# Loading and composing layer 1's weights first, and layer 0's from packed copies

## What was changed

1. The loads change places: four chunks of layer 1, then four of layer 0, then the remaining 256 columns of layer 1 (`w1_rest_in`), then the tokens. The labels are read from SBUF in three portions (2, 8 and 6 registers) ahead of the gathers that use them, instead of 16 at once.
2. PE composes layer 1's row blocks 0 and 1 before layer 0. Chunk 0 of it is multiplied in plain float32 from the tile as it was loaded (8 records); chunks 1 to 3 are three-pass as before, and their HIGH and LOW parts are made in two pieces, columns 392 to 904 first, then 0 to 392. The parts of chunk 0 are still made, as later fills need them.
3. Layer 0's weight chunks are copied into a new tile `w0_packed`, where the 128 weights of one (k, c) lie together; ACT copies c = 0, 1 and DVE c = 2, 3. `multiply_w0` reads that tile.
4. The bias matmuls become a fill of their own after `score0(0, 1)`; `multiply_w1(2, 0)` stands before `score0(0, 0)`, `multiply_w1(2, 1)` behind `turn_u0`, `multiply_lora_b1` on both sides of `turn_gated0`. ACT, DVE and POOL follow this order, and the fills are numbered anew.

All weight loads but the experts' now stand before the wait for the labels. The diff, cut; of what is removed, most stands in the code above:

```diff
+        w0_packed = sb("w0_packed", [P, KC, KC, P])
...
-        F_M0, F_M0_G0 = 0, 1
-        F_M1 = ((2, 3), (4, 5), (6, 7), (10, 11))
+        F_M1 = ((2, 0), (3, 1), (6, 8), (11, 12))
+        F_M0, F_M0_LAST, F_G0 = 4, 5, 7
+        F_G1 = 9
+        BANK_OF = (5, 7, 4, 6, 1, 3, 4, 0, 5, 4, 5, 6, 7)
+        M1_LOW_AT = ((3, 1), (4, 2), (5, 6), (7, 8))
...
+            load_cat1_w1(0)
+            sp.dma_start(labels_n[0:1, :, :], labels.rearrange("(a l) b -> a l b", a=1)).then_inc(labels_in, 16)
+            for k in range(1, KC):
+                load_cat1_w1(k)
             for k in range(KC):
                 sp.dma_start(w0_cat0_n[:, k, :], w0_cat0[:, k, :]).then_inc(w0_cat0_in[k], 16)
+            sp.dma_start(cat1_w1_n[:, :, NFIRST:NW], cat1_w1[:, :, NFIRST:NW]).then_inc(w1_rest_in, 16)
             load_x(0)
...
+            for b, label in enumerate(named(0, 0, 2, L0 - 1)):
+                gather_a0(b, label)
...
             def multiply_w0(k):
                 side0 = w0_cat0_n[:, k, D:D + SIDE]
+                pe.wait_ge(w0_low_packed, k + 1)
+                for c in range(KC):
+                    if c == KC // 2:
+                        pe.wait_ge(w0_high_packed, k + 1)
+                    last_one = c == KC - 1
+                    bank = banks[BANK_OF[F_M0_LAST if last_one else F_M0]]
+                    at = 0 if last_one else c * SIDE
+                    last = pe.matmul(bank[:, at:at + SIDE], w0_packed[:, k, c, :], side0,
+                                     start=k == 0 and at == 0, stop=k == KC - 1, skip_group_check=True)
+                    if k == KC - 1 and c >= KC - 2:
                         last.then_inc(prep_filled, 1)
+            def multiply_bias0():
+                bank = banks[BANK_OF[F_G0]]
+                for j in range(KC):
+                    last = pe.matmul(bank[0:U0, 0:SIDE], w0_cat0_n[:, j, D + SIDE:D + SIDE + U0],
+                                     w0_cat0_n[:, j, D:D + SIDE], start=j == 0, stop=j == KC - 1, skip_group_check=True)
+                last.then_inc(prep_filled, 1)
             def multiply_first_w1(k):
+                if k == 0:
+                    pe.wait_ge(cat1_w1_in[0], 16)
+                    for n, (a, b) in reversed(tuple(enumerate(BLOCKS))):
+                        for c in range(FIRST):
+                            at = NCAT + c * P
+                            pe.matmul(banks[BANK_OF[F_M1[c][n]]][:, 0:b - a], cat1_w1_n[:, 0, at:at + P],
+                                      cat1_w1_n[:, 0, a:b], start=True, stop=False, skip_group_check=True)
+                    return
+                for piece, n in enumerate((1, 0)):
+                    pe.wait_ge(cat1_w1_low, 2 * (k - 1) + piece + 1)
+                    for c in range(FIRST):
+                        multiply_w1(c, n, range(k, k + 1))
...
             for k in range(KC):
+                multiply_first_w1(k)
+            for k in range(KC):
                 multiply_w0(k)
-            multiply_first_w1(0)
+            pe.wait_ge(cat1_w1_low, W1_LOW_ALL)
+            multiply_w1(2, 0)
             pe.wait_ge(m0_copied, 1)
             score0(0, 0)
             score0(0, 1)
-            multiply_first_w1(1)
+            multiply_bias0()
             pe.wait_ge(const_step, 6)
             turn_u0(0, 0)
             turn_u0(0, 1)
-            multiply_first_w1(2)
+            multiply_w1(2, 1)
+            pe.wait_ge(*high_of(F_G0))
             adapt0(0, 0)
             adapt0(0, 1)
-            multiply_first_w1(3)
-            pe.wait_ge(cat1_w1_low, KC + 1)
-            multiply_w1(2, 0, range(KC - 1))
+            multiply_lora_b1(0)
             turn_gated0(0, 0)
             turn_gated0(0, 1)
-            multiply_w1(2, 0, range(KC - 1, KC))
-            multiply_w1(2, 1)
+            multiply_lora_b1(1)
             pe.wait_ge(exp_b0_low, 1)
             ffn0(0)
-            multiply_lora_b1(0)
-            multiply_lora_b1(1)
-
-            pe.wait_ge(*low_of(F_M1[2][1]))
+            multiply_w1(3, 0)
+
+            pe.wait_ge(*low_of(F_G1 + 1))
             side1(0, 0, range(KC - 1))
-            multiply_w1(3, 0)
             multiply_w1(3, 1)
...
+            def high_first(k, a, b):
                 act.wait_ge(cat1_w1_in[k], 16)
+                copy(cat1_w1_s[HIGH][:, k, a:b], cat1_w1_n[:, k, a:b]).then_inc(cat1_w1_high, 1)
+
+            def pack_w0(k):
+                act.wait_ge(w0_cat0_in[k], 16)
+                copy(w0_packed[:, k, 0:KC // 2, :],
+                     w0_cat0_n[:, k, 0:D].rearrange("p (d c) -> p c d", c=KC)[:, 0:KC // 2, :]).then_inc(w0_low_packed, 1)
+
+            high_first(0, 0, NFIRST)
+            for k in range(1, KC):
+                high_first(k, NB, NFIRST)
+                high_first(k, 0, NB)
+            for k in range(KC):
+                pack_w0(k)
+            act.wait_ge(w1_rest_in, 16)
+            copy(cat1_w1_s[HIGH][:, :, NFIRST:NW], cat1_w1_n[:, :, NFIRST:NW]).then_inc(cat1_w1_high, 1)
+            high_m1(0, 1)
+            high_m1(1, 1)
+            high_m1(0, 0)
+            high_m1(1, 0)
...
+            def pack_w0(k):
+                dve.wait_ge(w0_cat0_in[k], 16)
+                dve.tensor_copy(w0_packed[:, k, KC // 2:KC, :],
+                                w0_cat0_n[:, k, 0:D].rearrange("p (d c) -> p c d", c=KC)[:, KC // 2:KC, :]
+                                ).then_inc(w0_high_packed, 1)
+
+            for k in range(1, KC):
+                low_w1(2 * k - 1, k, NB, NFIRST)
+                low_w1(2 * k, k, 0, NB)
+            pack_w0(0)
             low_w1(0, 0, 0, NFIRST)
-            dve.wait_ge(*high_of(F_M0_G0))
+            for k in range(1, KC):
+                pack_w0(k)
+            dve.wait_ge(const_step, 6)
+            sum_m1(0, 1)
+            sum_m1(1, 1)
+            sum_m1(0, 0)
+            sum_m1(1, 0)
+            low_w1(2 * KC - 1, slice(0, KC), NFIRST, NW)
```

More of the change, by code:

```diff
@@ L151, in adaln_ffn_kernel @@
         x_loaded = [sem(f"x_loaded_{i}") for i in range(2)]
+        w0_low_packed, w0_high_packed = (sem(n) for n in ("w0_low_packed", "w0_high_packed"))
         w0_cat0_in = [sem(f"w0_cat0_in_{k}") for k in range(KC)]
@@ L211, in load_cat1_w1, with named, gather_a0 @@
                 sp.dma_start(cat1_w1_n[:, k, 0:NFIRST], cat1_w1[:, k, 0:NFIRST]).then_inc(cat1_w1_in[k], 16)
+            def named(row, a, b, most):
+                _, values = nc.values_load_multi_w_load_instructions(
+                    labels_n[0:1, row, a:b], engines=(mybir.EngineType.SP,), min_val=0, max_val=most)
+                return values
+            def gather_a0(b, label):
+                sp.dma_start(lora_a0_g[:, b:b + 1, :, :],
+                             lora_a0[bass.ds(label, 1)].rearrange("a p c r -> p a c r")
+                             ).then_inc(a0_gathered[b // 2], 16)
@@ L233, in _ @@
[L233 to L237, removed]
+            for b, label in enumerate(named(0, 0, 2, L0 - 1)):
+                gather_a0(b, label)
             sp.dma_start(exp_b_n[:, :, :], exp_b).then_inc(exp_b_in, 16)
-            for b in range(B):
+            for b, label in enumerate(named(1, 0, B, L1 - 1)):
                 sp.dma_start(lora1_g[:, b:b + 1, :, :, :],
-                             lora1[bass.ds(named1[b], 1)].rearrange("a p m c r -> p a m c r")
+                             lora1[bass.ds(label, 1)].rearrange("a p m c r -> p a m c r")
@@ L242, in _ @@
                              ).then_inc(lora1_gathered, 16)
             load_x(1)
-            for b in range(2, B):
-                gather_a0(b)
+            for b, label in enumerate(named(0, 2, B, L0 - 1)):
+                gather_a0(b + 2, label)
             sp.dma_start(b_base_all[:, :], b_base.rearrange("(a n) -> a n", a=1).to_broadcast([P, D])).then_inc(b_base_in, 16)
@@ L317, in low_m1 @@
                 low(m1[LOW], m1_f[:, c % 2, a:b], m1[HIGH]).then_inc(m1_low, 1)
+            low_m1(0, 1)
+            low_m1(1, 1)
             place_a0(0, 0)
             place_a0(1, 1)
+            low_m1(0, 0)
+            low_m1(1, 0)
             pool.wait_ge(exp_b0_high, 1)
@@ L378, in multiply_w0 @@
             def multiply_w0(k):
-                pe.wait_ge(w0_cat0_in[k], 16)
                 side0 = w0_cat0_n[:, k, D:D + SIDE]
[L383 to L395, removed]
-                        last.then_inc(prep_filled, 1)
@@ L398, in multiply_first_w1 @@
-            def multiply_first_w1(k):
[L400 to L403, removed]
+                pe.wait_ge(w0_low_packed, k + 1)
[8 more added lines that the diff above has]
+                    if k == KC - 1 and c >= KC - 2:
+                        last.then_inc(prep_filled, 1)
@@ L674, in _ @@
[L674 to L685, removed]
+            filled(F_M0_LAST)
@@ L686, in _ @@
+            copy(m0[0][:, KC - 1, 0:SIDE], banks[BANK_OF[F_M0_LAST]][:, 0:SIDE]).then_inc(prep_high, 1)
             act.wait_ge(exp_b_in, 16)
```

(39 more changed lines are left out.)

28 lines of the change are left out of this document (3 added, 25 removed).

## The computation

```python
# layer 0
c = x @ weight.T + bias + 0.5 * (x @ lora_A[label0[b]]) @ lora_B.T      # rank 32
logits = c @ route_w.T                                                  # 8 experts, best 1
x = x + sum_e gate[e] * (c @ A[e].T) @ Bw[e].T                          # rank 16
# layer 1
c = x @ W + (x @ lora_A[label1[b]]) @ lora_B[label1[b]]                 # rank 16
logits = c @ W_router.T                                                 # 8 experts, best 2, softmax
x = x + c @ W_base.T + b_base + 2 * sum_e w[e] * (c @ A[e].T) @ B[e].T
```

## Where the time went without the edit

| | |
|---|---|
| median of 3 runs | 97.14 us (97.13 to 97.64) |
| the profiled execution | 97.27 us |
| its span, first to last instruction | 95.2 us |
| PE busy | 86.7 us, 91% |
| DVE busy | 53.5 us, 56% |
| ACT busy | 29.9 us, 31% |
| POOL busy | 23.1 us, 24% |
| first matmul | 3.92 us after the span's start |
| chain of waits, share of PE | 75% |

### One profiled run, no edit

The page is one execution under the profiler, slowest core; times in us unless marked ns, Lnnn a source line. Parts: engine busy times, 40 slices in busy tenths (PEclk is TensorE's granted clock), DMA queues, the critical chain, the costliest instruction groups (busy, mean ns, idle before and its releaser), DMA issues.

```text
span 95.2 us, 1667 instructions
## 1 busy us (share of the span) xinstructions
PE 86.7 (91%) x576; PEld 83.4 (88%) x576; DVE 53.5 (56%) x187; ACT 29.9 (31%) x86; POOL 23.1 (24%) x47
## 2 busy tenths in 40 slices
PE   0399999999999999998999999999999999998950
PEld 0399999999989999996899999999999999997830
DVE  0000438448679643118659648659648689653880
ACT  5001454472547512332205230405230305222110
POOL 7992020029656822704000100400010200000000
PEclk9999999999999999999999999999999999999996
DMA  2989599996400639600001803020002002000036
GB/s 32 303 302 413 199 264 359 359 304 169 103 0 0 220 95 222 109 0 3 0 0 34 292 8 111 6 77 33 0 0 110 7 34 76 0 0 3 0 116 214
DMA packets 7018, 10.90 MB, mean 114 GB/s; under 512 B 738, under 2 KB 4322, under 8 KB 7010
## 3 DMA queue, kind: packets, MB, share of 16 engines
q1 hardware_dynamic: 7010, 10.80, 36.7%
HBM read 7.70 MB, written 2.10 MB: 103 GB/s over the span
## 4 chain that ended last, share of the span: by engine, by line
PE 75%; DVE 13%; DMA 3%; ACT 3%; issue 1%; DVEq 0%
PE acc L356 42%; PE layer L424 10%; PE layer L388 6%; PE layer L356 3%; DMA w_cat_n<-in_w_cat_dram 3%; PE bank_x_u L356 2%; PE bank_gated L388 2%; PE bank_x_u L348 2%; PE layer L348 2%; PE layer L434 1%; DVE m_f L769 1%; PE acc L488 1%; DVE gated L780 1%; DVE lora_b_s L744 1%; DVE gated L823 1%
## 5 line engine op out<-in xcount | busy, mean ns | idle before, releaser
L356 PE MATMUL acc<-m_b,x_t 128*128 128x408 f32 x84 | 18.0, 357 | 0.0
L356 PE MATMUL acc<-cat_w_s 128*128 128x392 f32 (+1 forms) x96 | 15.6, 315 | 0.0
L356 PEld LDWEIGHTS acc<-m_b,x_t 128*128 128x128 f32 x84 | 15.0, 188 | 0.3 <-issue 0.2
L356 PEld LDWEIGHTS acc<-cat_w_s 128*128 128x128 f32 x96 | 14.7, 189 | 0.2 <-issue 0.2
L744 DVE TENSOR_TENSOR cat_w_s<-cat_w_n,cat_w_s 128x904 fp32r<-128x904 f32 (+1 forms) x5 | 5.6, 1125 | 13.5 <-ACT cat_w_s L621 13.5
L356 PE MATMUL acc<-m_a,x_t 128*128 128x256 f32 x84 | 12.2, 285 | 0.0
L356 PEld LDWEIGHTS acc<-m_a,x_t 128*128 128x128 f32 x84 | 11.2, 190 | 0.1
L424 PE MATMUL layer<-m,x_t 128*128 128x168 f32 x64 | 10.3, 306 | 0.0
L388 PE MATMUL layer<-w_cat_n 128*128 128x136 f32 x24 | 6.5, 422 | 3.9 <-DMA w_cat_n<-in_w_cat_dram 3.9
L304 POOL CAST m_b<-lora_g 128x64 fp32r<-128x64 f32 x8 | 2.4, 294 | 31.1 <-PE acc L356 31.1
L388 PEld LDWEIGHTS layer<-w_cat_n 128*128 128x128 f32 x24 | 6.0, 329 | 3.9 <-DMA w_cat_n<-in_w_cat_dram 3.9
(11 more groups left out here) (97 smaller groups left out, 136.8 us busy)
## 6 DMA issues: line engine op xcount, KB each, us to landing
x_t<-in_x_turned_dram SPq DMA_DIRECT2D x4, 512.0 KB, 4.6
cat_w_n<-in_cat_w_dram SPq DMA_DIRECT2D x4, 452.0 KB, 5.3
out_dram<-y SPq DMA_DIRECT2D x7, 256.0 KB, 2.0
w_cat_n<-in_w_cat_dram SPq DMA_DIRECT2D x4, 340.5 KB, 4.2
g_stack<-g SPq DMA_DIRECT2D x3, 196.0 KB, 3.3
lora_a_g<-in_lora_a_dram SPq DMA_DIRECT2D x8, 64.0 KB, 2.6
cat_w_n<-in_cat_w_dram SPq DMA_DIRECT2D x1, 512.0 KB, 7.0
exp_b_n<-in_exp_b_dram SPq DMA_DIRECT2D x1, 512.0 KB, 7.6
```

The lines of the kernel that those rows point to most:

```text
L356: last = pe.matmul(dst, left[a], right[b], start=start and n == 0, stop=stop and n == 2, skip_group_check=True)
```

## Measured

Change in run time: -1.5%.

| | before | changed |
|---|---|---|
| median | 97.39 us (97.13 to 97.8, 4 runs) | 95.73 us (95.18 to 96.31, 4 runs) |
| profiled execution, its span | 97.27, 95.2 us | 96.31, 94.3 us |
| ratio of the times | | 0.985 (95%: 0.981 to 0.988) |

The account below looks back on a forecast made before the run. PE, busy 91%, bounds the kernel; only its opening changes. Start +0.4, chunk 0 +2.3, layer-0 weights -4.05, old wait -0.3, new waits +0.1 give -1.55; counted forward -1.7; taken -1.65: 95.5 us, range 94.6 to 96.8.

Parts of the forecast that it names:

- Start +0.4: PE's first load grows from 340.5 to 452 KB, so PE starts at 4.3 instead of 3.9: plus 0.4 us.
- Layer-0 weights -4.05: Layer 0's 32 records, with packed weights, go at 0.115 each: 3.7 us instead of 7.75, minus 4.05.
- Chunk 0, 4.25, and three chunks at 1.78: Layer 1's opening: fp32 chunk 0 takes 4.25 us, mostly at half clock, plus 2.3; three more chunks end at 13.9.
- No idle PE before 17.6: In the opening, until layer 0's weights end at 17.6, PE shows no idle over 0.3 us.
- The packing copies: Eight new copies on ACT and DVE, 0.3 to 0.6 us each, start about 10.1, covered before PE wants them at 13.9.
- The order behind it, -0.3 +0.1: After layer 0's weights: the 0.3 us wait on lora_b's low part goes; new waits, at ffn0's gated low part, add 0.1.
- The sum: All terms up to score0(1, 0): -1.55 by addition, -1.7 counted forward, -1.65 taken; forecast 95.5 us.
- new wait (1): Opening, at the last 512 KB or chunk 1's first piece: 1 us of idle PE, 96.5 us; chance 21%.
- full clock (2): Opening: clock full from the first matmul, PE waits for the piece until 7.9, three chunks end at 13.4: 95.0; 12%.
- The packing pays (4, experiment 1): Layer 0's weights: the rival said packing does not pay, something else sets the spacing: 4.05 more, 99.6 us; 3%.
- A later rise of the clock (3): Chunks 0 to 3: later rise costs 0.5 per us, gain gone at 3.3 later; 98.2 to 100.9 us; chance 4%.

Follow-up runs that it names:

- experiment 1: The changed kernel, but PE reads layer 0's weights four elements apart again, the packing copies running unused: 99.23 us, ratio 1.025.
- execution of 95.34: A profiled execution of the changed kernel, unaltered, run again for another profile: 95.34 us.
- experiment 5: Seven fp32 matmuls on a tile of ones ahead of PE's list: on the changed kernel 94.58 us, ratio 0.973; on the kernel before 97.47, ratio 1.004.
- third kernel of experiment 6: The changed kernel with seven matmuls ahead, chunk 0 alone in plain fp32, and the first load cut in two by columns: 95.13 us, ratio 0.978.
- experiment 2: The kernel before with the packing of layer 0's weights alone; loads, order and three-pass chunk 0 as before: 99.36 us, ratio 1.023.
- execution next to it (95.68): Profiled execution of the changed kernel with SP reading all 16 labels at once before the first gather: 95.68 us; median 95.65, ratio 0.985.
- experiments 5 and 6: The changed kernel with seven matmuls ahead: 94.58 us; then also with two fp32 chunks, these plus a cut first load, or the cut alone: 94.85, 94.94, 95.13.
- experiments 2, 3: The kernel before with the packing alone, 99.36 us; the same with POOL's clearing of g1_stack moved after placing the gathered lora_a, 96.72 us, ratio 0.996.
- first kernel of experiment 6: The changed kernel with seven matmuls ahead and chunks 0 and 1 of layer 1 both in plain fp32: 94.85 us, ratio 0.976.

## Afterwards

### Why the prediction came out, step by step

- *Start +0.4.* Predicted 4.3, measured 4.33.
- *Layer-0 weights -4.05.* Predicted 3.7 at 0.115 a record, measured 3.70 at 0.116; experiment 1 shows the stride as the cause.
- *Chunk 0, 4.25, and three chunks at 1.78.* This term was too small. I took the rise of the clock from one execution of before, 4.1 us after the first matmul. In the changed kernel's first profile chunk 0 took 4.69, all at half rate, and the 36 records behind it 5.91 instead of 5.34. The excess of 0.57 is 1.14 us at half rate, so the rise came at about 10.2, 5.8 after the first matmul. In the execution of 95.34 chunk 0 took 0.18 less than at half rate throughout, which is 0.36 us of full rate: the rise came near 8.5, 4.2 after. Both agree with the first entries, 10.16 and 8.53. One trace gave one value of something that moves. But the clock is not all of it: at 4.2, nearly the 4.1 that I had taken, chunk 0 still took 4.51, 0.26 more than summed. At full rate too, in experiment 5, it took 2.45 and not the 2.2 of the sum. The 0.85 ns a column left that out; what makes it up stays open. The 0.44 + 0.57 is why that profile shows -0.83 at `score0(1, 0)` and not the -1.65 predicted, while the faster execution shows -1.59.
- *No idle PE before 17.6.* Right. The landing of chunk 1, taken as 6.2, moves too: it came at 5.4 in this profile (issue at 1.56, 3.8 to landing), and its first piece was ready at 6.7. The load's row and, from the timeline, DVE's first two pieces:

```profile
DMA to landing us min/median/max: 3.8/3.8/3.8
...
6.06 1.17 DVE L767 TENSOR_TENSOR cat_w_s<-cat_w_n,cat_w_s 128x512 fp32r<-128x512 f32 x2 [6.06 <-ACT cat_w_s L635]
```

In experiment 5 the same load landed at 7.57 and in the third kernel of experiment 6 at 6.44.
- *The packing copies.* They were covered, as predicted. But experiment 2 shows DVE's first copy held behind POOL's clearing, which in the changed kernel too ends at 7.79. The prediction did not name that hazard; its copies come later, and that was luck. The changed kernel's timeline:

```profile
3.37 4.42 POOL L289 MEMSET g_stack<- 128x5184 f32 x1
11.42 0.40 DVE L875 COPY w_packed<-w_cat_n 128x256 f32<-128x256 f32 x1
```

- *The order behind it, -0.3 +0.1.* From the end of layer 0's weights to `score0(1, 0)`: predicted 18.3, measured 18.14, with no wait in the chain.
- *The sum.* That the median came out 0.2 from the forecast is in part errors that cancel. In the execution next to it (95.68) chunk 0 and the 36 records took 0.57 more than predicted; a start 0.2 earlier and the order behind, 0.16 shorter, took most of that back.
- *Rivals.* No new wait (1) decided. A full clock (2) did not come by itself; experiments 5 and 6 made it. Its mechanism was right: in the third kernel of experiment 6 PE waits for chunk 1's piece until 7.87 and ends the three chunks at 13.47, where the rival had 7.9 and 13.4. Its 95.0 was 0.4 above experiment 5's 94.58; why, no kept trace of a typical execution of that kernel shows. The 1.15 gained there is more than the rival's 0.5 also because the clock of the changed kernel rose later than I had taken (4.2 to 6.0 after the first matmul in four profiles, against 4.1). The packing pays (4, experiment 1). A later rise of the clock (3) did come, by 1.7 us, half of what would have cost the gain: I gave it as all or nothing, where it is a spread.

### What to carry to other kernels

Before moving work to the front of a PE-bound kernel, see whether its records there run at half rate, and put work there that is slow for another reason, or let PE do idle matmuls while the first load is under way: seven of them were worth 1.15 us here. Read weights for the array from elements that lie together; copies for it are nearly free once other engines have time. And check each piece in its new place: the same packing was worth +2.2, -0.5 or some -3.5 us, by the order around it.

### What the runs showed of the hardware

- The column of the granted clock reads 1.00 from the span's start in every trace here, also where records go at half rate; the list behind it begins with the rise (8.05 in the kernel before, 10.16 in the changed one). The pace of a known record tells the level: a packed 136-column record is 0.227 apart at 1.2 GHz and 0.116 at 2.4 GHz (experiment 2), a strided one 0.23 at either.
- With PE dense from its first matmul, full rate came 5.8 us after it in one execution and 4.2 in another of the same program. In experiment 1, with the same opening, it came at 7.79, 3.4 after the first matmul at 4.36, and chunk 0 took 4.13. In experiment 2, where PE stood for 2.2 us until 7.99, it came at 12.75.
- A DVE COPY of 256 elements took 4.12 us beside POOL's memset of 4.42 and 0.39 without it (experiments 2, 3). A DVE TENSOR_TENSOR was not held. From the timelines of the first kernel of experiment 6, beside the same memset, and of the changed kernel, with POOL idle:

```profile
3.37 4.42 POOL L291 MEMSET g_stack<- 128x5184 f32 x1
5.17 2.22 DVE L771 TENSOR_TENSOR cat_w_s<-cat_w_n,cat_w_s 128x904 fp32r<-128x904 f32 x2 [4.16 <-ACT cat_w_s L638]
...
11.72 1.11 DVE L767 TENSOR_TENSOR cat_w_s<-cat_w_n,cat_w_s 128x904 fp32r<-128x904 f32 x1
```

1.11 each in both. The Trainium skill, "Advanced Engine Details and Errata", VectorE Performance Modes, says that DVE's second SBUF port is shared with GpSimd and that DVE instructions using both ports and GpSimd's block each other. The 4.12 and the 0.39 agree with it; that this copy used both ports, no trace here shows.
